# A fused transformer layer with every engine's order rewritten and 25 score products taken twice

### What is the reference?

```python
h = concat([cls, patches @ W.T + b]) + pos      # 37 rows of 256
h = concat([h, txt], axis=1)                    # 549 rows of 256
x = layernorm(h)
q, k, v = ((x @ W_ + b_).reshape(b, 16, 16, t) for each)     # 16 heads of 16 x 549
attn = softmax(einsum('bhdt,bhds->bhts', k, v) * temperature, axis=-1)
h = h + einsum('bhdt,bhts->bhds', q, attn).reshape(b, t, d)
# feed-forward with blockwise FP4 (blocks of 16) of inputs and weights
x = layernorm(h)
gate, y = fp4(x) @ fp4(w_gate).T, fp4(x) @ fp4(w_up).T       # 704 columns each
h = h + fp4(silu(gate) * y) @ fp4(w_down).T
```

### What was edited?

The list of steps is replaced; nothing else is. All functions stand as they were. The first products of 25 units are now made by `score2`, whose handler was there and not used: it makes the first half's product of a full unit twice, into the same place.

The units of `score2` are 14 to 16, 18 to 22, 26, 37, 41, 43 to 47, 50 to 52, 54, 64, 65 and 68 to 70. The start:

```diff
-prime_exp load_temps.1 a_stats.0 load_raw.0 a_mean.0 a_eps.0 warm.2.0>0 a_rstd.0 warm.2.1>1 clear_q bias_high
-a_stats.1 first_bias.1>0 a_mean.1 a_norm.0 first_bias.0>1 a_eps.1 clear_stacks turn_x.0>2 first_bias.2>3 move_normed.0
...
+load_temps.2 prime_exp load_feed.4 a_stats.0 load_temps.1 a_mean.0 a_eps.0 load_text.2 a_rstd.0 warm.3.0>0
+clear_q warm.4.1>1 warm.3.2>0 a_norm.0 clear_stacks warm.1.3>1 turn_x.0>0 bias_high a_stats.3 first_bias.0>1
```

The units from about 13 to 22:

```diff
-max.7 rest.3 tok_product>6 max.8 store_q.2 exp.7 add_maps w_quant.1 store_parts.2 max.9 exp.8 load_raw.3 score.10 add_tokens
...
-turn_w.1>6 a_norm.4 store_q.3 max.12 turn_x.4>7 move_w.1 max.13 exp.12 w_scale.2 score.14 low_d.3 exp.13 score.15
-turn_w.0>6 max.14 store_parts.3 move_normed.4 score.16 max.15 load_q.2 proj_k.4>7 exp.14 invert.0.1 max.16
-exp.15 scale_q.0.1 w_inverse.2 exp.16 score.17 scale_k.4 w_norm.2 score.18 load_v.2 max.17 take_v.4 score.19
-max.18 exp.17 weigh.0.0.0>7 max.19 exp.18 score.20 w_max.3 weigh.0.0.1 high.4 score.21 max.20 store_q.4 exp.19
...
+scale_q.0.0 proj_q.2>7 max.13 store_parts.2 exp.12 w_inverse.4 load_feed.3 exp.13 w_floor.1 load_raw.5 score2.14
+score2.15 take_q.2 w_add.1 max.14 score2.16 store_q.2 tok_product>7 max.15 exp.14 max.16 exp.15 add_maps invert.0.1
+w_max.3 score.17 exp.16 scale_q.0.1 score2.18 max.17 w_take.1 score2.19 max.18 exp.17 max.19 load_k.2 exp.18
+score2.20 w_scale.3 w_quant.1 scale_k.3 exp.19 max.20 score2.21 weigh.0.0.0>6 high.3 max.21 weigh.0.0.1 exp.20
+rest_d.3 score2.22 exp.21 w_inverse.3 score.23 load_q.2 weigh.0.0.2 add_tokens middle.3 w_norm.3 load_v.2 score.24
```

The last units and the first feed-forward tile:

```diff
-c_eps.1 x_turn.0>6 max.65 c_rstd.1 move_x.0 max.66 score.67 exp.65 gate.0.1>6 max.67 exp.66 load_attn.2 c_norm.1
-score.68 x_max.1 exp.67 score.69 max.68 move_q.4 score.70 invert.3.1 max.69 exp.68 gate.0.0>7 scale_q.3.1 max.70
-exp.69 x_scale.1 score.71 exp.70 x_inverse.1 score.72 residual_d.2 c_stats.2 weigh.3.0.0>2 invert.4.0 c_mean.2
-scale_q.4.0 c_eps.2 weigh.3.0.1 x_norm_d.1 c_rstd.2 max.71 weigh.3.0.2 silu.0.0 x_abs.1 weigh.3.0.3 c_norm.2
-weigh.3.0.4 x_max.2 max.72 weigh.3.1.0>3 weigh.3.1.1 x_scale.2 exp.71 x_inverse.2 weigh.3.1.2 x_norm_d.2 exp.72
-weigh.3.1.3 x_floor.1 weigh.3.1.4 x_add.1 x_abs.2 invert.4.1 turn_w.7>0 x_floor.2 x_take.1 up.0.0>1 x_add_d.2
-silu.0.1 scale_q.4.1 move_w.7 up.0.1>4 gated.0.0 move_sums.3.0 x_take_d.2 move_sums.3.1 x_quant_d.1 weigh.4.0.0>0
...
+max.62 turn_w.5>6 move_w.3 score2.64 w_take.5 max.63 move_w.5 exp.62 x_inverse.1 gate.0.1>6 max.64 exp.63 invert.3.0
+x_norm_d.1 score2.65 exp.64 w_quant.5 up.0.1>7 load_attn.2 max.65 x_abs.1 x_floor.1 score.66 x_add.1 score.67
+max.66 silu.0.1 x_take.1 max.67 gate.0.0>6 residual_d.2 x_quant.1 c_stats.2 exp.65 c_mean.2 scale_q.3.0 gated.0.1
+exp.66 c_eps.2 x_turn.1>7 c_rstd.2 score2.68 exp.67 score2.69 max.68 move_x.1 score2.70 invert.3.1 c_norm.2 up.0.0>7
+scale_q.3.1 x_max.2 x_scale.2 x_inverse.2 silu.0.0 max.69 x_norm.2 weigh.3.0.0>6 max.70 weigh.3.0.1 gated.0.0
+weigh.3.0.2 exp.68 h_max.0 weigh.3.0.3 exp.69 weigh.3.0.4 h_scale.0 h_inverse.0 weigh.3.1.0>7 move_sums.3.0
+weigh.3.1.1 exp.70 h_norm.0 weigh.3.1.2 x_abs.2 invert.4.0 weigh.3.1.3 weigh.3.1.4 x_floor.2 h_abs.0 scale_q.4.0
+score.71 x_add_d.2 score.72 x_take_d.2 move_sums.3.1 gate.1.0>2 max.71 store_sums.3 x_quant.2 max.72 exp.71
+gate.1.1>3 h_add_d.0 exp.72 h_take_d.0 up.1.1>4 h_quant_d.0 load_attn.3 up.1.0>0 silu.1.1 invert.4.1 silu.1.0
```

More of the change, by code:

```diff
@@ L62 @@
 SCHEDULE = """
-load_text.0 load_w_a.0 load_text.1 load_bias_a load_temps.0 load_w_a.1 load_text.3 clear_first load_w_a.2 load_text.2
-prime_exp load_temps.1 a_stats.0 load_raw.0 a_mean.0 a_eps.0 warm.2.0>0 a_rstd.0 warm.2.1>1 clear_q bias_high
-a_stats.1 first_bias.1>0 a_mean.1 a_norm.0 first_bias.0>1 a_eps.1 clear_stacks turn_x.0>2 first_bias.2>3 move_normed.0
-proj_k.0 a_stats.3 a_mean.3 a_eps.3 proj_v.0 scale_k.0 a_stats.2 a_mean.2 a_eps.2 bias_rest proj_q.0 take_v.0
-a_rstd.1 store_kv bias_middle a_rstd.3 take_q.0 a_norm.1 high.0 bias_low turn_x.1>0 move_normed.1 a_norm.3
@@ L68 @@
[L68 to L72, removed]
@@ L73 @@
-scale_k.2 load_raw.2 w_inverse.1 score.5 load_q.1 max.4 proj_v.2>6 max.5 exp.4 proj_k.3>7 w_norm_d.1 exp.5
-load_v.1 score.6 w_abs.1 scale_k.3 proj_v.3>7 take_v.2 max.6 high.2 w_floor.1 exp.6 proj_q.2>6 rest_d.2 take_v.3
-w_add_d.1 middle.2 load_k.1 turn_q.0>7 high.3 low_d.2 score.7 move_q.0 w_take_d.1 score.8 take_q.2 score.9
-max.7 rest.3 tok_product>6 max.8 store_q.2 exp.7 add_maps w_quant.1 store_parts.2 max.9 exp.8 load_raw.3 score.10 add_tokens
-load_raw.4 exp.9 score.11 load_feed.3 a_stats.4 middle.3 turn_q.1>6 load_raw.5 invert.0.0 max.10 scale_q.0.0
@@ L78 @@
-load_feed.1 score.12 move_q.1 max.11 proj_q.3>7 exp.10 a_mean.4 a_eps.4 exp.11 w_max.2 a_rstd.4 score.13 take_q.3
-turn_w.1>6 a_norm.4 store_q.3 max.12 turn_x.4>7 move_w.1 max.13 exp.12 w_scale.2 score.14 low_d.3 exp.13 score.15
-turn_w.0>6 max.14 store_parts.3 move_normed.4 score.16 max.15 load_q.2 proj_k.4>7 exp.14 invert.0.1 max.16
-exp.15 scale_q.0.1 w_inverse.2 exp.16 score.17 scale_k.4 w_norm.2 score.18 load_v.2 max.17 take_v.4 score.19
-max.18 exp.17 weigh.0.0.0>7 max.19 exp.18 score.20 w_max.3 weigh.0.0.1 high.4 score.21 max.20 store_q.4 exp.19
@@ L83 @@
[L83 to L102, removed]
@@ L103 @@
-max.63 exp.62 score.64 x_quant_d.0 exp.63 max.64 score.65 move_w.5 invert.3.0 score.66 c_mean.1 exp.64 scale_q.3.0
-c_eps.1 x_turn.0>6 max.65 c_rstd.1 move_x.0 max.66 score.67 exp.65 gate.0.1>6 max.67 exp.66 load_attn.2 c_norm.1
-score.68 x_max.1 exp.67 score.69 max.68 move_q.4 score.70 invert.3.1 max.69 exp.68 gate.0.0>7 scale_q.3.1 max.70
-exp.69 x_scale.1 score.71 exp.70 x_inverse.1 score.72 residual_d.2 c_stats.2 weigh.3.0.0>2 invert.4.0 c_mean.2
-scale_q.4.0 c_eps.2 weigh.3.0.1 x_norm_d.1 c_rstd.2 max.71 weigh.3.0.2 silu.0.0 x_abs.1 weigh.3.0.3 c_norm.2
@@ L108 @@
-weigh.3.0.4 x_max.2 max.72 weigh.3.1.0>3 weigh.3.1.1 x_scale.2 exp.71 x_inverse.2 weigh.3.1.2 x_norm_d.2 exp.72
-weigh.3.1.3 x_floor.1 weigh.3.1.4 x_add.1 x_abs.2 invert.4.1 turn_w.7>0 x_floor.2 x_take.1 up.0.0>1 x_add_d.2
-silu.0.1 scale_q.4.1 move_w.7 up.0.1>4 gated.0.0 move_sums.3.0 x_take_d.2 move_sums.3.1 x_quant_d.1 weigh.4.0.0>0
-store_sums.3 x_quant.2 gated.0.1 weigh.4.0.1 weigh.4.0.2 h_max.0 weigh.4.0.3 weigh.4.0.4 x_turn.1>1 move_sums.4.0
-h_scale.0 turn_w.6>2 move_x.1 h_inverse.0 store_sums.4 move_w.6 gate.1.0>0 h_norm_d.0 h_abs.0 gate.1.1>1 silu.1.0
@@ L113 @@
[L113 to L122, removed]
@@ L123 @@
-store_out.1 h_quant_d.3 h_abs.4 h_add_d.4 h_turn.3.1>0 h_take_d.4 h_turn.3.0>2 move_h.3.1 h_quant_d.4 move_h.3.0
-final.2 h_turn.4.0>0 store_out.2 down.3>1 move_h.4.0 down.4>0 final.3 store_out.3 final.4 store_out.4
+load_text.0 load_w_a.0 load_temps.0 load_w_a.1 load_text.3 load_bias_a load_raw.0 clear_first load_text.1 load_w_a.2
+load_temps.2 prime_exp load_feed.4 a_stats.0 load_temps.1 a_mean.0 a_eps.0 load_text.2 a_rstd.0 warm.3.0>0
+clear_q warm.4.1>1 warm.3.2>0 a_norm.0 clear_stacks warm.1.3>1 turn_x.0>0 bias_high a_stats.3 first_bias.0>1
@@ new lines @@
+a_mean.3 move_normed.0 a_eps.3 first_bias.1>2 proj_k.0 w_max.0 proj_v.0 a_stats.1 a_mean.1 first_bias.2>0 a_eps.1
+take_v.0 bias_rest proj_q.0 scale_k.0 a_rstd.1 bias_middle w_scale.0 store_kv a_rstd.3 w_inverse.0 take_q.0
+load_tok.0 a_norm.1 high.0 bias_low turn_x.1>0 move_normed.1 a_norm.3 proj_k.1>0 rest_d.0 load_k0 a_stats.2
+w_norm.0 middle.0 proj_v.1>1 scale_k.1 load_v0 a_mean.2 a_eps.2 a_rstd.2 w_abs.0 store_q.0 low.0 proj_q.1>0
+take_v.1 high.1 a_norm.2 store_parts.0 w_floor.0 load_feed.2 rest_d.1 load_raw.1 turn_x.3>1 w_add.0 take_q.1
@@ new lines @@
+turn_x.2>2 load_q.0 move_normed.3 move_normed.2 store_q.1 score.0 middle.1 score.1 max.0 low.1 score.2 max.1
+proj_k.2>6 exp.0 w_take.0 max.2 store_parts.1 exp.1 load_tok.1 score.3 w_max.1 exp.2 score.4 load_q.1 max.3
+score.5 load_patches max.4 exp.3 proj_v.2>7 load_raw.4 max.5 exp.4 scale_k.2 score.6 load_k.1 exp.5 w_quant_d.0
+score.7 take_v.2 w_scale.1 proj_k.3>6 w_inverse.1 high.2 max.6 w_norm.1 proj_v.3>7 max.7 exp.6 load_v.1 score.8
+exp.7 rest.2 score.9 take_v.3 max.8 w_abs.1 score.10 max.9 turn_q.0>7 middle.2 max.10 exp.8 low.2 w_max.4 exp.9
@@ new lines @@
+load_raw.3 score.11 invert.0.0 load_maps exp.10 w_scale.4 score.12 max.11 move_q.0 max.12 score.13 exp.11 load_temps.3
+scale_q.0.0 proj_q.2>7 max.13 store_parts.2 exp.12 w_inverse.4 load_feed.3 exp.13 w_floor.1 load_raw.5 score2.14
+score2.15 take_q.2 w_add.1 max.14 score2.16 store_q.2 tok_product>7 max.15 exp.14 max.16 exp.15 add_maps invert.0.1
+w_max.3 score.17 exp.16 scale_q.0.1 score2.18 max.17 w_take.1 score2.19 max.18 exp.17 max.19 load_k.2 exp.18
+score2.20 w_scale.3 w_quant.1 scale_k.3 exp.19 max.20 score2.21 weigh.0.0.0>6 high.3 max.21 weigh.0.0.1 exp.20
@@ new lines @@
+rest_d.3 score2.22 exp.21 w_inverse.3 score.23 load_q.2 weigh.0.0.2 add_tokens middle.3 w_norm.3 load_v.2 score.24
+a_stats.4 weigh.0.0.3 a_mean.4 a_eps.4 max.22 weigh.0.0.4 a_rstd.4 w_abs.3 weigh.0.1.0>7 max.23 low.3 weigh.0.1.1
```

(38 more changed lines are left out.)

### Where does the old version spend its time?

The page is one execution under the profiler, slowest core; times in us unless marked ns, Lnnn a source line. Parts: engine busy times, 40 slices in busy tenths (PEclk is TensorE's granted clock), DMA queues, the critical chain, the costliest instruction groups (busy, mean ns, idle before and its releaser), DMA issues.

```text
span 151.2 us, 2933 instructions; the slowest of 8 cores (147.3 to 151.2 us)
## 1 busy us (share of the span) xinstructions
PE 131.1 (87%) x934; PEld 75.0 (50%) x934; DVE 123.5 (82%) x247; ACT 99.2 (66%) x252; POOL 69.5 (46%) x88
## 2 busy tenths in 40 slices
PE   5994759997978986799967997999999998979991
PEld 5872535675553332343322333543665665647781
DVE  1538937989999999979999989697769999998911
ACT  0515556594989999878999899699752632552310
POOL 7996588009205359797932082042405433131200
PEclk9999965999999999559999999599999999999999
DMA  5952876799999741650011111100021000000111
GB/s 90 233 192 69 156 178 150 146 269 195 280 202 267 144 123 38 150 143 0 2 28 32 37 35 32 44 2 0 4 47 52 2 0 0 4 27 0 35 35 52
DMA packets 14069, 13.21 MB, mean 87 GB/s; under 512 B 2776, under 2 KB 12436, under 8 KB 14055
## 3 DMA queue, kind: packets, MB, share of 16 engines
q1 hardware_dynamic: 13105, 12.14, 33.6%
q10 hardware_dynamic: 950, 0.90, 3.0%
HBM read 9.72 MB, written 3.31 MB: 86 GB/s over the span
## 4 chain that ended last, share of the span: by engine, by line
PE 49%; DVE 21%; ACT 18%; issue 9%; POOL 0%; DVEq 0%; ACTq 0%; POOLq 0%
ACT probs L875 13%; PE ps L1143 11%; PE ps L1170 11%; PE ps L1129 10%; PE ps L1201 5%; DVE neg_max L1308 4%; PE ps L1011 3%; PE ps L968 3%; DVE steps_home L1253 3%; DVE scaled_home L1249 2%; DVE temp_home L457 2%; PE ps L1183 2%; PE ps L1047 1%; DVE a_normed L1227 1%; DVE temp_home L1351 1%
## 5 line engine op out<-in xcount | busy, mean ns | idle before, releaser
L875 ACT ACTIVATE probs<-ps,neg_max 128x549 f32<-128x549 f32 x73 | 51.9, 721 | 10.4 <-DVE neg_max L1308 9.5
L1308 DVE TENSOR_REDUCE neg_max<-ps 128x1 f32<-128x549 f32 x73 | 49.8, 717 | 7.2 <-PE ps L1129 7.0
L1129 PE MATMUL ps<-v_stack,k_stack 128*128 128x275 bf16 (+3 forms) x132 | 24.2, 303 | 6.8 <-ACT probs L875 6.3
L1143 PE MATMUL ps<-probs,q_scaled 128*32 128x275 f32 (+6 forms) x340 | 26.3, 407 | 0.8 <-ACT kvq L776 0.4
L1170 PE MATMUL ps<-w_gate_up_t,x_home 128*128 128x352 f32 (+2 forms) x80 | 24.1, 480 | 1.3 <-ACT x_home L776 1.3
L1129 PEld LDWEIGHTS ps<-v_stack,k_stack 128*128 128x128 bf16 (+1 forms) x132 | 8.4, 103 | 24.5 <-ACT probs L875 19.0
L1170 PEld LDWEIGHTS ps<-w_gate_up_t,x_home 128*128 128x128 f32 (+2 forms) x80 | 12.6, 179 | 9.3 <-ACT x_home L776 2.2
L1143 PEld LDWEIGHTS ps<-probs,q_scaled 128*32 128x32 f32 (+1 forms) x340 | 9.0, 112 | 13.2 <-issue 9.8
L875 ACT ACTIVATION_READ_ACCUMULATOR probs<-ps,neg_max 128x1 f32 x73 | 15.0, 205 | 0.0
L1201 PE MATMUL ps<-w_down_t,kvq_w_home 128*128 128x256 f32 (+5 forms) x72 | 12.6, 348 | 0.1
L1011 PE MATMUL ps<-kvq_w_home,a_normed_t 128*128 128x256 f32 x48 | 12.5, 397 | 0.0
(11 more groups left out here) (116 smaller groups left out, 214.0 us busy)
## 6 DMA issues: line engine op xcount, KB each, us to landing
w_raw<-w_rows_dram SPq DMA_DIRECT2D x4, 352.0 KB, 6.7
v_stack<-split_scratch SPq DMA_DIRECT2D x18, 68.6 KB, 3.8
k_stack<-split_scratch SPq DMA_DIRECT2D x18, 68.6 KB, 2.7
split_scratch<-kv_parts SPq DMA_DIRECT2D x3, 384.0 KB, 5.4
h_rows<-txt_dram SPq DMA_DIRECT2D x7, 128.0 KB, 4.7
kvq_w_home<-wkvq_dram ACTq DMA_DIRECT2D x3, 256.0 KB, 6.4
tok_w_home<-tok_wt_dram SPq DMA_DIRECT2D x2, 384.0 KB, 6.6
w_raw<-down_rows_dram SPq DMA_DIRECT2D x2, 352.0 KB, 7.4
```

Of the source, the lines that this page charges most:

```text
L875: act.activation(pt[:, g % PROBS, :], unit_scores(g), ACT.Exp, bias=negmax[:, qi % 2, n:n + 1], accum_out=zsum[:, qi % 2, n:n + 1]).then_i ...
L1129: mm = pe.matmul(bank(2 * slot + f, rows, o, o + s1 - s0, base), weights, columns, start=True, stop=True)
L1143: mm = pe.matmul(bank(b, 32, 0, s1 - s0, 32 * e), qs[lo:lo + k, s, c, j, :], pt[lo:lo + k, slot_of(qi, u), s0:s1], start=(c == 0), stop=(c ...
L1308: dve.tensor_reduce(negmax[:, qi % 2, n:n + 1], unit_scores(g), AX_X, ALU.max, negate=True)\
```

### How fast was the old version?

| | |
|---|---|
| time, median of 3 runs | 153.2 us (152.29 to 154.65) |
| the profiled execution's own time | 152.98 us |
| its span, slowest core (core 0) | 151.2 us |
| span, granted clock of core 0 | 151.2 us, 0.944 |
| span, granted clock of core 4 (the shortest) | 147.3 us, 0.988 |
| TensorE (PE), busy | 131.1 us, 87% |
| VectorE (DVE), busy | 123.5 us, 82% |
| ScalarE (ACT), busy | 99.2 us, 66% |
| GpSimd (POOL), busy | 69.5 us, 46% |

### Faster or slower?

The edit cost 2.2% of the run time.

The changed kernel takes 157.7 us (median of 4 runs, 155.22 to 158.82) against 153.35 us for the kernel before beside it: slower, ratio 1.0215, interval 1.0137 to 1.0294, which leaves open whether by more than 2%. (The ratio is of undisturbed runs alone; the median is of all four.) The profiled execution took 157.21 us, its spans are 150.0 to 155.4 us.

The account below looks back on a forecast made before the run. The prediction took ScalarE as the longest step of each unit, then TensorE's remaining work and clock as setting the end. It summed 153.2 - 2.8 (clock) - 0.5 (end) = 149.9 us, range 146.5 to 154.5.

Parts of the forecast that it names:

- the other moves between VectorE and GpSimd nearly cancel: Steps moved between VectorE and GpSimd, beyond the repeats and the end: claimed to nearly cancel, with no time in the sum.
- The clock: Half-speed TensorE at 62 to 68 us: repeats in the lean stretch before would remove most dips, gaining 2.5 to 3 us.
- most repeats hide in TensorE's gaps: 25 repeated products, about 0.15 us each, 3.8 us of TensorE: most were claimed to fall in its idle gaps.
- The end: After the units: up products moved forward, 2.5 us of TensorE, against two silus' added table loads; together 0.5 us gain.
- The unit's longest step: From about 36 to 105 us: ScalarE's 0.72 us exponential plus 0.2 us read-back, against 0.72 us on VectorE.
- The way to the other side: Clock falls as before elsewhere, repeats and table loads add 1.5 + 2.6 us less 0.5: about 156.5 us; slower by over 2% 0.15.

### Why was the prediction wrong?

I had forecast 149.9 us (146.5 to 154.5) with a chance of one half for faster; the kernel takes 157.7 us for 153.35, ratio 1.0215.

**The main cause: the new order of the steps, which loses its time between units 36 and 64.** In the median core the changed kernel is 5.7 us ahead at unit 13, 1.7 us at unit 28 and 1.9 us at unit 36; from there to unit 64 it needs 29.0 us for 25.1. With 0.5 us more at the end, it is 2.5 us behind when the cores finish (152.8 for 150.3). Runs show where the loss lies. The repeats don't explain it: added to the kernel before they gave ratio 1.0012, and the new order without them still has 1.0138 (1.0039 to 1.0237). It isn't in the order from unit 64 on: put back, it gave 157.71 us. A kernel with the old order up to unit 32 and the new one from there took 157.24 us: it was 0.2 us behind the kernel before at unit 36 and needed 29.7 us from there to unit 64. With the new order up to unit 32 and the old one from there, units 36 to 64 took 26.4 us.

Two readings of these 4 us are left. One is work put off: on cores near the median the first 28 units take 34.7 us for 35.2, but VectorE gets 29.07 us of work done in them for 32.89, and the projections of the last tile and weight passes that the kernel before had finished by then run between units 28 and 64, where VectorE is busy 37.35 of 39.0 us, for 32.95 of 35.3. The other is how the steps of units 36 to 64 are interleaved. The kernel that begins with the old order had put off nothing by unit 28, and yet lost as much between 36 and 64, at the full clock and with VectorE busy only 25.65 of 29.6 us. So the second is enough for a loss of this size; the first is argued from busy times and not shown, and why this interleaving is slower stays open.

What used up the head start of unit 13 is read from traces: the token map and the temperatures of tile 3 are issued 10 and 14 us later, SyncE's queue stood from about 24 to 27 us behind a load that waited for q to reach DRAM, and on seven of the eight cores TensorE waited 1.2 to 3.7 us for the stacks of unit 13. Unit 22 follows GpSimd's sum of the maps by 7.2 to 9.7 us in all 48 cores seen with this order. With the stacks loaded ahead of the other transfers, and three VectorE passes moved back, unit 13 came 0.5 us earlier, GpSimd's wait for the map grew from 2.8 to 7.0 us on core 7, unit 28 came 2.2 us later and the kernel took 158.69 us, ratio 1.0344 for 1.0215 with intervals that just overlap. That suggests that such lateness costs; the map loaded early was not tried, so no run shows the gain from taking it away. The Trainium skill, "TensorE: Matmul & The Clock Gate", in the table at its head, says that the other compute engines work through their queues strictly in order; the trace agrees, as the exponential of unit 22 stood behind a weight pass that waited 1.57 us for GpSimd.

**Step that failed first: "the other moves between VectorE and GpSimd nearly cancel".** I had priced the passes and not the order, and had looked only from 36 us on, though unit 0's exponential starts at 23.3 us. A step moved on one engine also moves what the other engines wait for, and this one term, set at nothing, takes the median core from 1.9 us ahead at unit 36 to 2.0 us behind at unit 64 (95.2 for 93.2).

**The clock: 2.5 to 3 us expected, nothing measured.** I took the half-clock stretch at 62 to 68 us for a loss that repeats would remove, and had units 14 to 22 run in the lean stretch before it. That was misread: on core 0 their exponentials start between 44.4 and 53.1 us, where TensorE was busy 7.39 of 8 us at the full clock, and of the units in the lean stretch (56 to 62 us) only unit 26 is taken twice. Added to the kernel before, the repeats left the dip on every core, though on three of them it lasted 3.4 us in place of 6.8: core 1 was granted 0.50 there after TensorE had been busy 3.67 of 6 us. No run put repeats into the lean stretch. In the changed kernel it went, and one of 6.8 us came at 75 to 82 us, behind 5 us in which TensorE was busy 3.35: the new order had moved the lean stretch too. The mean granted clock rose from 0.963 to 0.970 only. Without the repeats the new order had 0.957, and a time within the measurement's spread of that with them (ratios 1.0138 and 1.0215, overlapping). That most repeats hide in TensorE's gaps was right in the old order, where they cost no time; in the new one, with 3.0 us more of matmul, any cost lies within that spread.

I had also compared core 4 (147.3 us, clock 0.988) with core 0 (151.2 us, 0.944) and called the 3.9 us the clock's. With the changed order core 4 has clock 0.989 and takes 150.0 us: 2.7 us more at the same clock, which is the order's price with the clock left out. The slowest cores differ by more, 155.4 us for 151.2. Cores 2 and 7 (155.0 and 155.4 us) each have two more half-clock stretches of 3.4 us, at 41 to 44 and 61 to 65 us, the first beginning just after core 7's TensorE had idled 3.7 us for the stacks; cores 5 and 6 have the first alone and take 152.8 and 153.4 us; cores 0, 1, 3 and 4 have neither and take 150.0 to 152.8 us. The clock is not the whole of it, as core 7's mean of 0.956 is above the 0.944 of the slowest core before.

**The end: 0.5 us gain expected, 0.5 us loss measured.** From unit 64 the median core takes 57.6 us for 57.1 in the kernel before. The parts were right in kind: in the changed kernel the up products move forward, and each silu among exponentials costs a table load before and after it. With the old order put back from there it took 57.2 us, so the sum is close to nothing. ScalarE, core 3 of the changed kernel:

```profile
97.62 1.28 ACT L912 ACT_TABLE_LOAD   x1
98.91 0.46 ACT L912 ACTIVATE tok_w_home<-ps 101x352 f32<-101x352 f32 x1
99.39 1.28 ACT L876 ACT_TABLE_LOAD   x1
100.69 0.72 ACT L876 ACTIVATE probs<-ps,neg_max 128x549 f32<-128x549 f32 x1
101.30 0.19 ACT L876 ACTIVATION_READ_ACCUMULATOR probs<-ps,neg_max 128x1 f32 x1
101.40 0.71 ACT L876 ACTIVATE probs<-ps,neg_max 128x549 f32<-128x549 f32 x1
```

One silu of 0.46 us takes 3.07 us out of the exponentials. The Trainium skill, "ScalarE: Activation LUTs", "What ACT_TABLE_LOAD costs", gives about 1283 ns for the load and about 1380 ns more for a drain at every switch. The trace has the first, 1.28 us, and no gap for the second: the silu starts 1.29 us after its load does.

**The unit's longest step.** I added 0.72 us of exponential and 0.2 us of read-back to 0.92 us on ScalarE. The rows above start their exponentials at 100.69 and 101.40: 0.7 us a unit, since the read-back overlaps the next one's start. VectorE needs nearly as much (three maxima in 2.0 us), and with its weight and normalisation passes it, not ScalarE, is the fullest engine among the units (32.89 of 35.2 us before). I looked for slack on the wrong engine.

**The way to the other side** that I named, dips elsewhere with repeats and table loads on top for 156.5 us (its terms add up to 156.8), came near the time by another road: the dips did move, but repeats and table loads cost less than these runs resolve, and the loss lies in the order of units 36 to 64. That its figure is near is luck.

**What stays open:** which steps between units 36 and 64 hold the others, and how much of the changed kernel's loss there is the work put off by its first units. The kernels joined at a unit show the place and not the reason, and two of them, with the new order first, came out about 12 us over the kernel before, lost at the joint.

### What carries over to other kernels?

An engine that reaches a point earlier has gained nothing until the work that it left behind is counted: cut both traces at the same piece of work, and compare busy time as well as the clock on the wall. To find where a new order loses, join the old and the new list at one point, both ways, and compare the stretches beyond the joint. A new order of one DMA queue is a new order of every engine: look for the transfer that each in-order engine waits on, and what stands behind it. And before a repeated product is counted on to keep the clock up, look in the trace whether it runs in the stretch before the dip at all, and afterwards whether that stretch got fuller.

### What was not expected of the hardware?

- The half clock came after the same lean stretch although products were repeated elsewhere: core 1 of the kernel before with repeats fell to 0.50 at 62 to 68 us after 3.67 of 6 us busy. The changed kernel's core 0 kept the full clock at 62 to 68 us, where TensorE was busy 6.00 of 6 us, and lost it behind the next lean stretch, 3.35 of 5 us.
- One issue on SyncE's queue isn't of one length: the patches took 0.63 us to issue on core 3 and 2.44 us on core 7 of the same execution, with the stacks queued behind them.
- Eight cores that run one program drift apart by events of a few us: in the changed kernel they reach unit 20 between 44.9 and 48.4 us, and the three latest of them end last.
